# Expert slots: transposes ahead of the gate product, the y copy ahead of the rotation, and one VectorE operation for bound and product

### Which function is being tuned?

```python
x  = L0_attn_x                       # [2, 1024, 256] f32
xn = layernorm(x)
# attention: 16 heads of 16, 4 key heads, rotation of Q and K, softmax over 1024 keys
attn = softmax(rope(xn @ Wq) @ rope(xn @ Wk).T / 4) @ (xn @ Wv) @ Wo
# experts: 8 of 256 -> 256 -> 256, the two best of each token
top, selected = top_k(xn @ Wr, 2)
probs = softmax(top)
for e in range(8):
    w_e = where(selected == e, probs, 0).sum(-1, keepdims=True)
    g = clip(silu(xn @ Wg[e]), -7, 7)
    out += ((g * (xn @ Wu[e])) @ Wd[e]) * w_e
return x + attn + out
```

### What was edited?

On TensorE, the transposes of slot t+1 stand ahead of the gate and up product of slot t, and not behind it. On ScalarE, the copy of the turned rows stands ahead of silu. On VectorE, bound and product are one `scalar_tensor_tensor` (upper bound only); y of slot t-1 is copied behind the product of slot t and ahead of the rotation; a rotation part is done as sum and low part in one slot and swap (with cosine, where VectorE has it) in the next; the third maximum of a score step is taken in the slot after it. The last six rotation parts lie in other slots, and the cosines of VectorE have a semaphore of their own.

```diff
-        PART_SLOTS = (1, 3, 5, 7, 9, 11, 14, 17, 20, 23, 26, 29)
+        PART_SLOTS = (1, 3, 5, 7, 9, 11, 13, 15, 19, 24, 29, 34)
...
             def expert(t, i, last=False, beside=()):
-                act.wait_ge(gu_ready, t + 1)
-                act.activation(act_g[i], gu_ps[i][:, 0:F], ACT.Silu).then_inc(silu_ready, 1)
                 if not last:
                     act.wait_ge(xt_ready, t + 2)
                     act.activation(rows_t[1 - i].rearrange("p c n -> p (c n)"), xt_ps[1 - i],
                                    ACT.Copy).then_inc(rows_t_ready, 1)
+                act.wait_ge(gu_ready, t + 1)
+                act.activation(act_g[i], gu_ps[i][:, 0:F], ACT.Silu).then_inc(silu_ready, 1)
...
+            def take_low(v, h, k):
+                i = 4 * k + 3
+                dve.wait_ge(mx_scored, scored(v, i))
                 dve.wait_ge(gain_ready, STEPS * v + k + 1)
-                nc.vector.tensor_tensor_reduce(larger, max_bank(v, i + 1), gain[k % 2], scale=1.0, scalar=-FAR,
+                nc.vector.tensor_tensor_reduce(larger, max_bank(v, i), gain[k % 2], scale=1.0, scalar=-FAR,
                                                op0=ALU.add, op1=ALU.max,
                                                accum_out=mx[h][:, k, 0:1]).then_inc(mx_taken, 1)
...
                 take_a(v, v, k)
-                take_b(v, v, k)
+                take_high(v, v, k)
+
+            def first_low(n):
+
+                v, k = n // STEPS, n % STEPS
+                take_low(v, v, k)
...
             def expert(t, i):
                 dve.wait_ge(silu_ready, t + 1)
-                nc.vector.tensor_scalar(act_g[i], act_g[i], CLAMP, -CLAMP, ALU.min, ALU.max).then_inc(clip_done, 1)
-                dve.wait_ge(clip_done, t + 1)
                 if t >= 2:
                     dve.wait_ge(y_ready, t - 1)
-                nc.vector.tensor_tensor(act_h[i], gu_ps[i][:, F:2 * F], act_g[i], ALU.mult).then_inc(act_ready, 1)
+
+                nc.vector.scalar_tensor_tensor(act_h[i], act_g[i], CLAMP, gu_ps[i][:, F:2 * F],
+                                               ALU.min, ALU.mult).then_inc(act_ready, 1)
...
             for t in range(SLOTS):
-                if t >= 2:
-                    take_y(t - 2, (t - 2) % 4, t % 2, 16 * ((t - 2) // 4) if t >= 6 else None)
                 expert(t, t % 2)
+                for n in shared_with(t - 1):
+                    first_low(n)
+                if t >= 1:
+                    take_y(t - 1, (t - 1) % 4, (t - 1) % 2, 16 * ((t - 1) // 4) if t >= 5 else None)
+                if t == 0:
+                    rope_sum(1)
+                    rope_low_part(1)
+                    rope_swap(1)
+                if part_at(t) is not None:
+                    rope_sum(part_at(t) + AHEAD)
+                    rope_low_part(part_at(t) + AHEAD)
+                if part_at(t - 1) is not None:
+                    rope_swap(part_at(t - 1) + AHEAD)
                 for n in shared_with(t):
                     first_max(n)
-                if t == 0:
-                    rope_sum(1)
-                    rope_step(1)
-                if part_at(t) is not None:
-                    rope_sum(part_at(t) + AHEAD)
-                    rope_step(part_at(t) + AHEAD)
-            for t in range(SLOTS - 2, SLOTS):
-                take_y(t, t % 4, t % 2, 16 * (t // 4), last_y_ps if t == SLOTS - 1 else None)
+            take_y(SLOTS - 1, (SLOTS - 1) % 4, 0, 16 * ((SLOTS - 1) // 4), last_y_ps)
...
             def expert(t, i, loads, beside=()):
 
-                last = t == SLOTS - 1
-                gate_up(t, i)
-                if not last:
+                if t == 0:
+                    gate_up(t, i)
+                if t < SLOTS - 1:
                     load_expert(t + 1, (i + 1) % 4)
+                    pe.wait_ge(rows_t_ready, t + 1)
                     pe.wait_ge(rows_loaded[(i + 1) % 4], loads)
                     to_columns(t + 1, (i + 1) % 4)
+                if t:
+                    gate_up(t, i)
                 if t < 2:
                     queries_keys(2 * B - 1, [t + 1])
                 for n in beside:
                     first_step(n)
                 if t:
                     down(t - 1, (i - 1) % 4)
```

More of the change, by code:

```diff
@@ L248, in build @@
         cos_done = sem("cos_done")
+        vector_cos_done = sem("vector_cos_done")
         sin_done = sem("sin_done")
@@ L271, in build @@
         silu_ready = sem("silu_ready")
-        clip_done = sem("clip_done")
         act_ready = sem("act_ready")
@@ L582, in _ @@
                 gather_rows(t)
-                if part_at(t - 4) is not None and part_at(t - 4) + AHEAD < NP:
-                    q = part_at(t - 4) + AHEAD
+                if part_at(t - 5) is not None and part_at(t - 5) + AHEAD < NP:
+                    q = part_at(t - 5) + AHEAD
                     if q >= 3:
@@ L890, in rope_sum @@
                     n, rows_q = (q - 1) % NB, part_rows(q - 1)
-                    dve.wait_ge(cos_done, q)
+                    by_vector = sum(vector_cos(o) for o in range(q))
+                    if vector_cos(q - 1):
+                        dve.wait_ge(vector_cos_done, by_vector)
+                    else:
+                        dve.wait_ge(cos_done, q - by_vector)
                     dve.wait_ge(sin_done, q)
@@ L903, in rope_sum, with rope_low_part @@
                                                 rope_a[n][0:rows_q, P:P + QUART], ALU.subtract).then_inc(rope_done, 1)
-            def rope_step(q):
+            def rope_low_part(q):
                 if 2 <= q <= NP + 1:
@@ L913, in rope_step, with rope_swap @@
                                             rope_hi[n][:, :].bitcast(F32), ALU.subtract).then_inc(lo_ready, 1)
+            def rope_swap(q):
                 if q < NP:
@@ L925, in rope_step @@
                         nc.vector.tensor_tensor(rope_a[n][0:rows_q, 0:HALF], projected(k, m)[0:rows_q, :],
-                                                cos_s[0:rows_q, k % 2 * HALF:(k % 2 + 1) * HALF], ALU.mult).then_inc(cos_done, 1)
+                                                cos_s[0:rows_q, k % 2 * HALF:(k % 2 + 1) * HALF], ALU.mult).then_inc(vector_cos_done, 1)
             dve.wait_ge(inverse_ready, 1)
@@ L934, in _ @@
             nc.vector.tensor_scalar(slot_ei[:, :], slot_e[:, :], float(E - 1), None, ALU.min).then_inc(experts_known, 1)
-            rope_step(0)
+            rope_swap(0)
             dve.wait_ge(gate_exp, 1)
@@ L947, in take_a, with take_high @@
                 nc.vector.reduce_max(mx[h][:, STEPS + k, 0:1], max_bank(v, i), axis=X_AXIS).then_inc(mx_taken, 1)
-            def take_b(v, h, k):
+            def take_high(v, h, k):
                 i = 4 * k + 2
@@ L952, in take_b @@
                 nc.vector.reduce_max(mx[h][:, STEPS + k, 1:2], max_bank(v, i), axis=X_AXIS).then_inc(mx_taken, 1)
-                dve.wait_ge(mx_scored, scored(v, i + 1))
+            def take_low(v, h, k):
+                i = 4 * k + 3
+                dve.wait_ge(mx_scored, scored(v, i))
                 dve.wait_ge(gain_ready, STEPS * v + k + 1)
-                nc.vector.tensor_tensor_reduce(larger, max_bank(v, i + 1), gain[k % 2], scale=1.0, scalar=-FAR,
+                nc.vector.tensor_tensor_reduce(larger, max_bank(v, i), gain[k % 2], scale=1.0, scalar=-FAR,
                                                op0=ALU.add, op1=ALU.max,
                                                accum_out=mx[h][:, k, 0:1]).then_inc(mx_taken, 1)
+            def take_b(v, h, k):
+                take_high(v, h, k)
+                take_low(v, h, k)
             def join_maxima(v, h):
```

### What does the profiler show before the change?

How to read it: one execution, slowest core, us unless ns; L and a number is a source line. 1 busy time by engine, 2 the same in 40 slices (tenths; PEclk the granted TensorE clock), 3 DMA queues, 4 the chain that set the end, 5 groups by cost and what they waited for, 6 DMA issues and landing times.

```text
span 532.2 us, 11114 instructions
## 1 busy us (share of the span) xinstructions
PE 508.3 (96%) x4016; PEld 283.0 (53%) x4016; DVE 385.5 (72%) x907; ACT 408.0 (77%) x551; POOL 170.1 (32%) x214
## 2 busy tenths in 40 slices
PE   8999888789899989999999999999999999999997
PEld 7835778778788864434444444444444444344433
DVE  4684877779677757888888878888878878874123
ACT  2635655546455659999999999999999999998672
POOL 4005755544322100304354225424264134500000
PEclk9999999999899999999999999999999999999999
DMA  8981444765455212213222313303313303100101
GB/s 283 371 265 41 118 162 128 207 169 157 143 148 150 53 59 78 65 41 84 79 61 76 88 39 80 100 26 80 90 33 93 88 22 86 37 3 22 49 31 60
DMA packets 41429, 52.77 MB, mean 99 GB/s; under 512 B 9792, under 2 KB 27584, under 8 KB 41376
## 3 DMA queue, kind: packets, MB, share of 16 engines
q1 hardware_dynamic: 29152, 34.36, 21.9%
q0 software_dynamic: 3408, 9.31, 6.7%
q10 hardware_dynamic: 8816, 8.40, 4.7%
HBM read 36.18 MB, written 15.60 MB: 97 GB/s over the span
## 4 chain that ended last, share of the span: by engine, by line
PE 80%; DVE 12%; issue 4%; ACT 2%; DMA 1%; DVEq 0%; ACTq 0%
PE bank L1291 24%; PE bank L1281 11%; PE bank L1223 9%; PE bank L1165 8%; PE bank L1182 8%; PE bank L1233 5%; PE bank L1134 3%; PE bank L1328 3%; PE bank L1277 3%; DVE xn_t L955 2%; DVE xn L996 1%; PE bank L1124 1%; DVE xn L1029 1%; DVE rope_low L912 1%; PE bank L1201 1%
## 5 line engine op out<-in xcount | busy, mean ns | idle before, releaser
L753 ACT ACTIVATE big<-bank 128x1024 f32<-128x1024 f32 x256 | 249.8, 1024 | 12.4 <-PE bank L1281 11.1
L1291 PE MATMUL bank<-big,v_st 128*32 128x128 f32 (+2 forms) x1696 | 154.3, 435 | 2.2 <-DVE xn L1029 2.2
L1281 PE MATMUL bank<-qs,kb 64*128 64x512 f32 x512 | 130.9, 418 | 0.7 <-ACT big L753 0.7
L947 DVE TENSOR_REDUCE mx<-bank 128x1 f32<-128x512 f32 x128 | 87.8, 686 | 38.8 <-PE bank L1167 38.2
L952 DVE TENSOR_REDUCE mx<-bank 128x1 f32<-128x512 f32 x128 | 87.3, 682 | 13.9 <-PE bank L1175 12.1
L955 DVE CUSTOM_DVE_ANT_0 xn_t<-bank,xn_t 128x512 f32<-128x512 f32 x128 | 87.9, 687 | 1.2
L709 ACT ACTIVATE xn_t<-bank 128x512 f32<-128x512 f32 x128 | 76.3, 596 | 10.9 <-PE bank L1167 3.7
L1223 PEld LDWEIGHTS bank<-xn,work 128*128 128x128 f32 x624 | 76.5, 195 | 4.2 <-ACT work L686 1.0
L1223 PE MATMUL bank<-xn,work 128*128 128x128 f32 x624 | 77.6, 278 | 0.8 <-ACT xn L728 0.8
L1281 PEld LDWEIGHTS bank<-qs,kb 64*128 64x128 f32 x512 | 62.6, 184 | 29.4 <-ACT big L753 20.0
L1291 PEld LDWEIGHTS bank<-big,v_st 128*32 128x32 f32 x1696 | 33.7, 107 | 56.2 <-issue 53.5
(11 more groups left out here) (146 smaller groups left out, 587.2 us busy)
## 6 DMA issues: line engine op xcount, KB each, us to landing
qs<-q_hl SPq DMA_DIRECT2D x64, 128.0 KB, 2.8
rows_out<-xn ACTq DMA_DIRECT2D x37, 128.0 KB
ka<-k_hl SPq DMA_DIRECT2D x64, 64.0 KB
kb<-k_hl SPq DMA_DIRECT2D x64, 64.0 KB, 2.3
xs<-in_L_attn_x SPq DMA_DIRECT2D x4, 512.0 KB, 7.0
big<-in_L_ffn_Wg SPq DMA_DIRECT2D x16, 128.0 KB, 6.1
big<-in_L_ffn_Wu SPq DMA_DIRECT2D x16, 128.0 KB, 6.1
big<-in_L_ffn_Wd SPq DMA_DIRECT2D x16, 128.0 KB, 6.1
```

Source lines behind the costliest of these rows:

```text
L753: act.activation(probs[kt % 2][:, 2 * j:2 * j + 2, :].rearrange("p r q -> p (r q)"), st_ps[j][:, :], ACT.Exp, scale=1.0 / math.sqrt(HD)).t ...
L947: nc.vector.reduce_max(mx[h][:, STEPS + k, 0:1], max_bank(v, i), axis=X_AXIS).then_inc(mx_taken, 1)
L1281: last = mm(out[i], kb[p][half[i], kt // QT, keys], qs[q][half[i], j, :], start=False, stop=True, skip_group_check=kt % QT > 0)
L1291: last = mm(o_ps[32 * r:32 * (r + 1), columns], v_st[p][:, key_block(kt), :], probs[kt % 2][:, r, columns], start=(kt == 0 and columns.sta ...
```

### How long did it take before?

| quantity | before |
|---|---|
| time, median of 3 | 533.32 us |
| profiled execution | 534.01 us, span 532.2 us |
| TensorE busy over the span | 508.3 us (96%) |
| VectorE, ScalarE, GpSimd busy | 385.5, 408.0, 170.1 us |
| expert slots | from 47.0 to about 194 us |
| in them, `down` (L1233) waiting for the y copy (L1006) | 12.6 us in 11 waits, longest 2.0 |
| silu (L718), one | 381 ns |
| bound (L996), one | 587 ns mean, 0.29 us to 1.27 us |
| product (L1000), one | 0.42 us |
| y copy (L1006), one | 0.41 us |
| rotation: sum (L893), low part (L912), swap (L919), cosine (L925), one | 0.68, 0.68, 0.71, 0.67 us |

### What was expected?

TensorE sets the time in the expert stage. 533.3 - 10 (ahead of slot 17) + 12 (new chain, slots 17 to 38) + 2 (rotation delaying it) = 537 us, range 531 to 544.

### Did it help?

Slower: a run takes 1.5% more time than it did.

The changed kernel took 543.53 us (median of 10 runs, 537.0 to 549.57); the kernel before, run beside it, took 533.55 us (531.81 to 535.43). The ratio is 1.0147, with a 95% interval from 1.0109 to 1.0185: the change made the kernel slower. The ratio is smaller than that of the two medians because it leaves out the four longest runs of the changed kernel, in which TensorE's mean granted clock was 0.984 to 0.987.

The account below looks back on a forecast made before the run.

Parts of the forecast that it names:

- this chain: Slots 17 to 38: TensorE idles through silu, joined operation, low maximum to score step; about 1.7 us, 11 times, 18.7 us.
- 2 us more for rotation work: Slots 17 to 38: some 2 us more lost where rotation work delays the chain to the next score step.
- 0.2 us for the transposes: Score slots: 0.2 us of each 1.7 us idle time, which the moved transposes no longer fill.
- 74.0: Slots 17 to 38: unstalled length, 16 x 3.73 + 5 x 2.87 = 74.0 us; 92.7 with the new chain.
- 14 us: Slots 17 to 38: 12 us lost (92.7 against 81.0 us) and some 2 us more from rotation work.
- The gain ahead of slot 17: Slots 1 to 17: with the y copy freed from the rotation, 10 of the 11 us come back.
- 11 us of the 57.9: Slots 1 to 17: excess over the unstalled 46.8 us, as the down product waits for VectorE, held by rotation.
- the projection in slot 1: Slots 1 to 17: about 0.9 us for a projection, added to 16 x 2.87 for the unstalled 46.8 us.
- the 2.87 us assumed: Expert stage: unstalled length of a slot without a score step; one with a step takes 3.73 us.
- TensorE's clock: Idle time this frequent may bring TensorE's clock down, as once near 140 us; counted only in the upper range.

### Why the kernel became slower, and where the prediction was off

**The main cause is that the low maximum was moved behind the next slot's product.** The low maximum is the third of the three maxima that VectorE takes of a score step. TensorE's next score step waits for all three. With the third one deferred, that wait needs the gate product of the same slot to be finished, then silu, then VectorE's product, then the maximum, and TensorE does nothing else meanwhile, since the down product, whose inputs are ready, stands behind the score step in its program. In the 11 slots whose predecessor also had a score step it sat idle for 17.7 us together. With the maximum put back into its own slot and all else of the change kept, the kernel took 526.6 us instead of about 541 to 543, and is then faster than the 533.3 us of before. With the maximum alone deferred in the kernel before, it took 560.6 us.

**The idle time in the score slots.** The prediction had seen this chain, with 11 waits of 1.7 us (18.7 us) and 2 us more for rotation work that delays it. TensorE waited 17.7 us in 11 waits, rotation included, so the mechanism and the count hold, and each term was somewhat too large. Eight of the waits are 1.54 us, which is silu, joined product and low maximum alone; the prediction had added 0.2 us for the transposes, which no longer stand in this gap, but what has left a gap doesn't lengthen the chain that fills it. The three longer waits, 1.63 to 1.87 us, make 0.7 us together where 2 us were counted for the rotation; the two longest have rotation work ahead of the maxima. The waits were thus 3.0 us shorter than forecast. Against that, TensorE was busy for 76.2 us in this stretch where the prediction had 74.0. With the maximum put back it was busy for 74.6 us at a granted clock of 1.00; the other 1.6 came with a clock of 0.98, one gate product taking 2.87 us instead of 1.95. The two errors point opposite ways, and that the stretch from slot 17 to 38 grew by 12.9 us where 14 us had been predicted is in part luck.

**The gain ahead of slot 17, predicted at 10 us, came to 5.2 us.** This is the term that was mis-sized. The prediction had put 11 us of the 57.9 down to the down product waiting for the y copy, by taking the unstalled slots from the length. The trace of the kernel before has only 8.1 us of such waits in this stretch, in 7 waits; one reason for the gap is the projection in slot 1, counted at 0.9 us, for which that slot is about 2 us longer than another (50.83 to 55.75 us). These waits were gone, as predicted, and the slots from 3 to 15 ran at 2.90 us each (60.6 to 95.4 us on the timeline), near the 2.87 us assumed. Without its two new waits the changed kernel's slots 1 to 17 would have taken 48.7 us, a gain of 9.2: so 0.8 us of the 10 were never there, and 4.0 us went to transfers, of which the prediction had none, as it had set only VectorE's work against TensorE's.

With the transposes ahead of the gate product, the gathered rows of slot 4 are wanted before the gate product of slot 3, and TensorE waited 2.0 us for them. GpSimd issued their gather at 56.29 us, behind two rotation products, the first of which waited for VectorE's swap of rotation part 1. That swap came later than before the change because of the new order on ScalarE. The timelines of the kernel before and, behind them, of the changed kernel:

```profile
46.90 1.28 ACT L718 ACT_TABLE_LOAD   x1
49.09 0.38 ACT L718 ACTIVATE xn<-bank 128x256 f32<-128x256 f32 x1 [0.90 <-PE bank L1223]
55.24 1.25 POOL L549 DMA_INDIRECT xn<-xn_d,token_of  x1 [0.16 <-issue]
```

```profile
49.30 1.28 ACT L722 ACT_TABLE_LOAD   x1
50.59 0.38 ACT L722 ACTIVATE xn<-bank 128x256 f32<-128x256 f32 x1
56.29 1.26 POOL L549 DMA_INDIRECT xn<-xn_d,token_of  x1 [0.15 <-issue]
...
60.36 0.41 PE L1237 MATMUL bank<-ident,xn 128*128 128x128 f32 x2 [1.99 <-DMA xn<-xn_d,token_of]
```

ScalarE loads a table of 1.28 us ahead of its first silu. Before, this ran beside the gate product of slot 0 (from 47.03 us); now it stands behind the copy of the turned rows, silu ends 1.5 us later, and VectorE's rotation work behind it begins 1.2 us later (51.35 us instead of 50.17). The gather is issued 1.05 us later, although the gate product of slot 0 begins 0.4 us earlier (46.62 us); counted from that product it is 1.5 us later. By these numbers the new order on ScalarE makes, as an estimate, most of the 2.0 us; no run tested it.

In the profiled execution another 2.0 us went to the load of the attention's keys ahead of slot 16. The wait for gathered rows was there, at 1.7 to 2.0 us, in the changed kernel and in all three of its variants (the maximum put back, the rotation parts in their old slots, the keys loaded earlier). The wait for the keys was absent from the three variants; the one with the maximum put back has the same program up to slot 17, and there slots 1 to 17 took 50.3 us, 7.6 us less than before.

**The sum, predicted at 537 us, came to 543.5.** The profiled execution is 7.2 us longer than that of before, against 3.7 us forecast: 4.8 us less gain ahead of slot 17, 1.1 us less loss behind it. Its time, 541.2 us, accounts for most of the difference. The rest of the median goes with TensorE's clock, which the prediction had put into its upper range only. Over the executions of the changed kernel the span follows the mean granted clock: 535.2 us at 0.999, 539.4 at 0.997, 541.2 at 0.994, 547.8 at 0.984. With the maximum put back, the times lay between 525.7 and 530.3 us, at clocks of 0.996 to 1.0. With the maximum alone deferred in the kernel before, the clock was 0.88 between slots 17 and 38 and 0.973 over the execution, but in that trace it had also fallen once ahead of slot 17, where nothing was changed. That idle time among the score slots lowers the clock fits all of this and was not tested by itself; why some executions of one kernel are hit harder than others stays open.

**The rest of the change.** Removing VectorE's second operation and freeing the y copy from the rotation paid ahead of slot 17 only. Among the score slots, with the maximum put back, the stretch took 81.1 us against 81.0 before the change: the maxima now stand behind a y copy that itself waits for the down product, and in some slots behind rotation work as well, and the next score step still lost 6.6 us to them (eight waits of 0.3 to 0.4 us and three of 0.9 to 1.5). What each of these parts is worth by itself was not measured.

### What carries over to other kernels?

Before an operation is moved later on one engine, list who waits for its semaphore and what stands ahead of it in its new place: if that includes the product of the very engine that waits, the move closes a loop, and each turn of it is idle time. A move that relieves one engine also moves the time at which others must have delivered; here transposes moved ahead of a 1.8 us product wanted gathered rows 1.8 us earlier, and the gather's issue stood behind other work, which the same change had made later. An average busy share tells none of this: VectorE lost 20 us of work and the kernel became slower.

### What did the runs show of the hardware?

Short waits that repeat can go with more than their own length: 20.3 us of waits, the longest 3.3, in the kernel before with the maximum deferred came with a granted clock of 0.88 and 11.5 us more busy time of TensorE for the same instructions, gate products of 1.95 us taking up to 3.62. In the changed kernel 17.7 us of waits, the longest 1.9, came with a clock of 0.98.

The removed bound had been dearer than its work. It took from 293 to 1287 ns in the kernel before. The timeline of that kernel:

```profile
82.62 1.28 POOL L560 TENSOR_TENSOR rope_a<-raw_k,cos_s 64x512 f32<-64x512 f32 x1
...
82.92 1.14 DVE L996 TENSOR_SCALAR xn<-xn 128x256 f32<-128x256 f32 x1 [1.77 <-ACT xn L718]
...
90.17 0.29 DVE L996 TENSOR_SCALAR xn<-xn 128x256 f32<-128x256 f32 x1 [1.53 <-ACT xn L718]
```

The one that began inside a GpSimd product ended only after it (84.06 against 83.90 us); the other, with GpSimd idle, took 0.29 us. The joined operation, which reads one operand from SBUF and one from PSUM, took 411 to 423 ns in all 39 slots, beside GpSimd or not. In the changed kernel this one lay inside a GpSimd product:

```profile
90.97 1.61 POOL L567 TENSOR_TENSOR rope_b<-rope_b,sin_s 64x512 f32<-64x512 f32 x1 [2.25 <-DVE rope_b L925]
...
91.90 0.42 DVE L1017 SCALAR_TENSOR_TENSOR xn<-xn,bank 128x256 f32<-128x256 f32 x1 [0.45 <-ACT xn L722]
```

The Trainium skill, page "SBUF — State Buffer", section "Who interferes with whom", says that a VectorE instruction in a 2-port mode and a GpSimd instruction exclude each other for their whole length, while one with at most one SBUF input outside those modes does not contend. The traces agree with both halves as far as lengths can show it; the mode in which the bound ran stands in no row.
